# A product-key MoE layer on eight cores: the scatter's moving rows as one contiguous run per token

## The edit

`hit_i`, `hit_p` and with them the masked rows `a_sb` are laid out token by token, the 32 blocks of one token side by side, where before four tokens stood side by side for each block. The moving operand of the scatter is then 32 neighbouring f16 for each of the 4 masks, where it was every fourth f16. In VectorE's three instructions of 128x512 a build, the value of the table is now the same along the innermost axis, and the block numbers are read from every fourth element of `iota`; both had runs of four neighbours. The column rows (`b_sb`, L1049) keep their layout. The numbers that are computed are the same.

```diff
         def a_rows(n, part, g):
-            whole = a_sb[:, n].rearrange("p u (s b i r) -> p u s b i r", s=2, b=BUILD // LANES, r=LANES)
-            return whole[:, :, part, g // LANES, :, g % LANES]
+            at = (part * BUILD + g) * NI
+            return a_sb[:, n, :, at:at + NI]
...
-        hit_i = s.take(BUILD * NI, F16).rearrange("p (b i r) -> p b i r", b=BUILD // LANES, r=LANES)
-        hit_p = s.take(2 * BUILD * NI, F16).rearrange("p (s b i r) -> p s b i r", s=2, b=BUILD // LANES, r=LANES)
+        hit_i = s.take(BUILD * NI, F16).rearrange("p (g i) -> p g i", g=BUILD)
+        hit_p = s.take(2 * BUILD * NI, F16).rearrange("p (s g i) -> p s g i", s=2, g=BUILD)
...
-                def by_lanes(m, count):
-                    part = tab16[:, m, t0:t0 + BUILD].rearrange("p (b r) -> p b r", r=LANES)
-                    return part.unsqueeze(2).to_broadcast([P, BUILD // LANES, count, LANES])
-
-                def counted(count):
-                    return iota[:, 0:count].unsqueeze(1).to_broadcast([P, BUILD // LANES, count, LANES])
-
-                dve.tensor_tensor(hit_i, counted(NI), by_lanes(0, NI), ALU.is_equal).then_inc(sem("build_chain"), 1)
+                in_lanes = [P, BUILD // LANES, P, LANES]
+                second = tab16[:, 1, t0:t0 + BUILD].rearrange("p (b r) -> p b r", r=LANES)
+
+                def by_token(m):
+                    return tab16[:, m, t0:t0 + BUILD].unsqueeze(2).to_broadcast([P, BUILD, NI])
+
+                dve.tensor_tensor(hit_i, iota[:, 0:NI, 0].unsqueeze(1).to_broadcast([P, BUILD, NI]), by_token(0), ALU.is_equal).then_inc(sem("build_chain"), 1)
...
-                    dve.tensor_tensor(hit_p[:, part], hit_i, by_lanes(2 + part, NI), ALU.mult).then_inc(sem("build_chain"), 1)
+                    dve.tensor_tensor(hit_p[:, part], hit_i, by_token(2 + part), ALU.mult).then_inc(sem("build_chain"), 1)
```

More of the change, by code:

```diff
@@ L716, in mask_rows @@
                 for u in range(NQ - ACT_MASKS, NQ):
-                    last = copy(a_sb[:, n % 2, u], hit_p.rearrange("p s b i r -> p (s b i r)"), umask[:, u:u + 1])
+                    last = copy(a_sb[:, n % 2, u], hit_p.rearrange("p s g i -> p (s g i)"), umask[:, u:u + 1])
                 last.then_inc(sem("a_masked"), 1)
@@ L1043, in build @@
                 for part in range(2):
-                    dve.tensor_tensor(hit_p[:, part], hit_i, by_lanes(2 + part, NI), ALU.mult).then_inc(sem("build_chain"), 1)
+                    dve.tensor_tensor(hit_p[:, part], hit_i, by_token(2 + part), ALU.mult).then_inc(sem("build_chain"), 1)
                 dve.wait_ge(sem("build_chain"), 3 * n + 3)
                 for u in range(NQ - ACT_MASKS if n >= ACT_FROM else NQ):
-                    last = dve.tensor_scalar(a_sb[:, n % 2, u], hit_p.rearrange("p s b i r -> p (s b i r)"), umask[:, u:u + 1], None, ALU.mult)
+                    last = dve.tensor_scalar(a_sb[:, n % 2, u], hit_p.rearrange("p s g i -> p (s g i)"), umask[:, u:u + 1], None, ALU.mult)
                 last.then_inc(sem("a_built"), 1)
-                dve.tensor_tensor(b_sb[:, n % 2].rearrange("p (b j r) -> p b j r", b=BUILD // LANES, r=LANES), counted(P),
-                                  by_lanes(1, P), ALU.is_equal).then_inc(sem("b_built"), 1)
+                dve.tensor_tensor(b_sb[:, n % 2].rearrange("p (b j r) -> p b j r", b=BUILD // LANES, r=LANES), iota.unsqueeze(1).to_broadcast(in_lanes),
+                                  second.unsqueeze(2).to_broadcast(in_lanes), ALU.is_equal).then_inc(sem("b_built"), 1)
             def product(k):
```

## The computation

```python
x = x + attn(layernorm(x))                 # linear attention with decay, 512 tokens x 256
q = layernorm(x) @ Wq.T                    # 4 heads, two halves of 64
sx, ix = top_k(sim[0], 8); sy, iy = top_k(sim[1], 8)
scores, pk = top_k(sx[..., :, None] + sy[..., None, :], 8)   # 8 picks per head, 32 per token
indices = ix * 128 + iy                    # of the picks; rows of a table of 4096
w = silu(hidden @ down[indices]) * softmax(scores)
experts = sum(w * up[indices])
x = x + mlp + experts
```

## The kernel as it stood

| | before |
|---|---|
| median of 3 runs | 244.56 us |
| the profiled execution: its own time, its span | 244.88 us, 243.1 us (core 6) |
| cores' spans | 237.3 to 243.1 us |
| PE busy, x matmuls | 210.5 us (87%), 1194 |
| PEld busy | 139.7 us (57%) |
| DVE busy | 172.5 us (71%), 400 instructions |
| ACT busy | 132.1 us (54%) |
| POOL busy | 77.4 us (32%) |
| chain that ended last | PE 52%, DVE 20%, issue 11%, DMA 6% |

### Profiler output for the unedited kernel

One profiled execution on the slowest core, in us unless ns is written; L12 is line 12 of the kernel. 1 busy time (PEld: TensorE's weight loads), 2 busy tenths in 40 slices (PEclk: granted clock), 3 DMA queues, 4 the chain that ended last, 5 costly groups with the idle time before them and its releaser, 6 DMA issues.

```text
span 243.1 us, 3310 instructions; the slowest of 8 cores (237.3 to 243.1 us)
## 1 busy us (share of the span) xinstructions
PE 210.5 (87%) x1194; PEld 139.7 (57%) x1194; DVE 172.5 (71%) x400; ACT 132.1 (54%) x175; POOL 77.4 (32%) x45
## 2 busy tenths in 40 slices
PE   7199729799999990199999999998989969999995
PEld 2178628344444430175766447564658859889884
DVE  2445086469999974648594869999999999996400
ACT  2664405578659893902869778745564354443100
POOL 0320000005834630392110099553430713213300
PEclk9778865788888886558888888888889999999999
DMA  5999980006920011000000000000000000000000
GB/s 148 192 305 346 317 313 12 0 0 218 382 94 1 0 43 43 0 3 0 1 0 4 0 0 0 0 3 1 0 3 0 0 4 0 24 0 22 3 22 22
DMA packets 5648, 15.35 MB, mean 63 GB/s; under 512 B 1088, under 2 KB 3904, under 8 KB 4224
## 3 DMA queue, kind: packets, MB, share of 16 engines
q1 hardware_dynamic: 5360, 14.89, 19.4%
q10 hardware_dynamic: 272, 0.26, 0.3%
HBM read 14.10 MB, written 0.52 MB: 60 GB/s over the span
## 4 chain that ended last, share of the span: by engine, by line
PE 52%; DVE 20%; issue 11%; DMA 6%; SPq 4%; ACT 3%; POOL 1%; DVEq 0%; POOLq 0%
PE psum L325 28%; PE psum L501 10%; DMA zone<-in_wd 6%; PE psum L487 6%; DVE late L1076 4%; PE psum L406 4%; DVE small L1044 2%; PE psum L390 2%; DVE embs L276 2%; DVE small L1036 2%; DVE one_hot L1049 2%; DVE one_hot L1047 2%; PE psum L347 2%; DVE scaled L1076 2%; DVE small L743 1%
## 5 line engine op out<-in xcount | busy, mean ns | idle before, releaser
L325 PE MATMUL psum<-small,embs 128*128 128x512 f16 x192 | 52.4, 437 | 0.0
L1232 POOL TENSOR_TENSOR embs<-scaled,embs 128x1024 f16<-128x1024 f32 x16 | 36.2, 2275 | 32.0 <-ACT embs L529 25.2
L501 PE MATMUL psum<-embs 128*128 128x256 f16 x384 | 44.2, 275 | 2.1 <-POOL embs L276 1.3
L501 PEld LDWEIGHTS psum<-embs 128*128 128x128 f16 x384 | 37.9, 99 | 7.7 <-issue 2.0
L325 PEld LDWEIGHTS psum<-small,embs 128*128 128x128 f16 x192 | 21.0, 109 | 26.6 <-issue 26.5
L487 PE MATMUL psum<-one_hot 128*128 128x128 f16 x256 | 32.7, 297 | 2.7 <-DVEq L1080 1.6
L646 ACT ACTIVATE zone<-psum,small 128x512 f32<-128x512 f32 x32 | 21.5, 683 | 22.9 <-PE psum L325 22.9
L487 PEld LDWEIGHTS psum<-one_hot 128*128 128x128 f16 x256 | 29.3, 116 | 6.5 <-issue 5.2
L529 ACT ACTIVATE embs<-scaled 128x1024 f16<-128x1024 f32 x22 | 23.3, 1058 | 14.4 <-DVE scaled L1076 8.1
L325 PE MATMUL psum<-small,late 128*128 128x512 f16 x96 | 25.4, 436 | 0.0
L325 PE MATMUL psum<-zone 128*128 128x256 f16 x96 | 15.0, 335 | 10.9 <-POOL zone L1236 10.9
(11 more groups left out here) (152 smaller groups left out, 299.0 us busy)
## 6 DMA issues: line engine op xcount, KB each, us to landing
embs<-in_down SPq DMA_DIRECT2D x4, 1024.0 KB, 22.2
embs<-in_up SPq DMA_DIRECT2D x4, 1024.0 KB, 10.5
zone<-in_wg SPq DMA_DIRECT2D x1, 1024.0 KB, 12.0
zone<-in_wu SPq DMA_DIRECT2D x1, 1024.0 KB, 12.9
zone<-in_wd SPq DMA_DIRECT2D x1, 1024.0 KB, 15.8
zone<-in_wq SPq DMA_DIRECT2D x1, 512.0 KB, 11.7
late<-small SPq DMA_DIRECT2D x16, 32.0 KB, 1.9
out<-late SPq DMA_DIRECT2D x4, 128.0 KB, 1.7
```

The lines of the kernel that those rows point to most:

```text
L325: last = pe.matmul(dst, stat(s, k), mov(m, k), start=(n == 0), stop=(n == 3 * ks - 1))
L501: last = pe.matmul(bank(UP_BANK[c % 2])[:, 0:D], g_s[:, c % 2, m, i, :], up_w(w, i), start=(i == 0 and (m, w) == HALVES[0]), stop=(i == NI ...
L1232: pool.tensor_tensor(parts[:, m, 1], scaled[:, m % NSCALED], parts[:, m, 0], ALU.subtract).then_inc(sem("emb_lo"), 1)
```

## Forecast, written ahead of the run

It took VectorE and TensorE to bound the kernel in turns: 244.56 us less 0.8 gained on TensorE plus 2.1 lost on VectorE is 245.9 us. It predicted 245.7 us, range 241.6 to 248.0 us.

## On the chip

Slower: a run takes 0.77% more time than it did.

| | before | after |
|---|---|---|
| median of 18 runs each | 244.32 us | 246.04 us |
| ratio, 95% interval | | 1.0077, 1.0052 to 1.0102 |
| cores' spans, profiled execution | 237.3 to 243.1 us | 240.2 to 245.6 us |
| PE busy | 210.5 us | 202.5 us |
| DVE busy | 172.5 us | 179.0 us |

The change makes the kernel slower by 0.8%. TensorE's busy time falls by 8 us: the scatter's matmuls are busy for 19.1 us where it was 32.7 us, while the up projection's (L501) rise from 44.2 to 47.8 us, part of them at a lower granted clock. VectorE's busy time rises by 6.5 us.

A forecast was written before the change was run, and what follows sets the result against it.

The forecast's parts named there:

- VectorE and TensorE take turns, and VectorE's last build holds a scatter near the end: VectorE nearly always busy from about 153 us, TensorE back to back from 208.9; scatter at 218.15 waits for the last build.
- Each instruction of 128x512 goes from 0.42 to 0.69 us: VectorE's 24 such instructions, slowed by a constant innermost operand: 0.27 us more each, 0.8 us a build.
- Waits for GpSimd swallow the extra work of the builds at 156 and 168 us and part of the next: VectorE: those two builds free, the builds at 194, 202, 212 us keep about 0.5, 0.8, 0.8: 2.1 us lost.
- The load of the strided column rows is the limit of the scatter: TensorE: loads limit the 117.5 ns pair; contiguous moving rows save some 15 ns a pair, 0.24 us a scatter.
- The faster scatters among the z blocks shorten the way to the end: TensorE: a few scatters there lie on the path, with two at the end: about 0.8 us gained together.
- The builds ahead of the first product: VectorE's early builds: no cost was entered; only builds at 156, 168, 194, 202 and 212 us were counted.
- The strongest way to the other side: Scatter: strided moving rows set the 117.5 ns; pair at about 65 ns gives about 241.7 us; faster by over 0.5%: 0.30.

## Review

### Why the prediction was right in its sum and wrong in two of its terms

The main cause of the slowdown is VectorE's share of the change: the three instructions of 128x512 in each build take 0.68 us instead of 0.42 us once the innermost axis of one operand is constant, and VectorE is the engine that holds up the end in the last five builds. From the first product to the one behind the last build the kernel takes 4.2 us more, and the faster scatters give back only the 2.0 us behind it. On two other chips, on both of which the kernel before takes 240.7 us, the two halves were run apart. With the moving rows read as before and only VectorE's instructions changed, the kernel took 245.8 us (ratio 1.020); with only the moving rows contiguous it took 238.6 us (0.989); the whole change took 243.5 us (1.012). In the measurement that is predicted here it was 246.04 against 244.32 us (1.008).

- **VectorE and TensorE take turns, and VectorE's last build holds a scatter near the end: right.** After the change that scatter waits 1.22 us for VectorE at 222.68 us.
- **Each instruction of 128x512 goes from 0.42 to 0.69 us: right.** The median is 686 ns for the comparison and 691 ns for the two products. "VectorE: DVE Perf Modes" in the Trainium skill, section "What auto-detection actually checks", has a 16-bit operation with two inputs run at double rate only where every operand has a step of one; the trace agrees in kind, with 420 ns before and 1.6 times as long, 686 ns, with a step of zero and of four. Which of the two steps is to blame in the comparison no run tells; in the products only the constant operand changed.
- **Waits for GpSimd swallow the extra work of the builds at 156 and 168 us and part of the next, so that five builds cost 2.1 us: wrong.** They cost 4.2 us: 0.85 and 0.97 us in the two builds that were to be free, 0.79 us in the one that was to cost 0.5, and 0.8 us in each of the last two, as predicted. The step took the end of a wait as fixed in time, with the same work behind it. In the last build GpSimd waits for ScalarE and ScalarE for VectorE: GpSimd starts 2.45 us after VectorE's product both before and after, so the wait moves along and stays as long. In the build at 156 us the wait ends at almost the same place (17.5 and 17.6 us behind the first product), but it now stops VectorE in a product that makes `hit_p` and no longer in the masked rows, so 3.3 us of the build lie behind it where it was 2.5 us. In the build at 168 us both happen. The Trainium skill, "SBUF — State Buffer", section "Who interferes with whom", says that a VectorE instruction with two SBUF inputs contends with a GpSimd instruction that reads SBUF; the trace agrees, 2.61 us against 0.68 us undisturbed, and it holds in the slower form of the instruction as well.
- **The load of the strided column rows is the limit of the scatter, so contiguous moving rows give 0.24 us a scatter: wrong.** They gave 0.83 us at a clock of 0.81 and 0.98 us at 1.00. The loads kept their stride, and a pair of load and matmul fell from 117.5 to 65.6 and 56 ns. That the loads were busy for 96% of the time before was read as their being the limit. But they are busy for all of the time after, at almost twice the pace: their records last a median of 113 ns each even now, so they overlap and show no limit. That the pace was the same at both clocks was the useful sign, and it fitted the moving operand just as well. "SBUF — State Buffer" in the Trainium skill, section "Door 1: The DMA port swizzle", gives eight 16-bit elements as the stride that stays free; for TensorE's moving operand the runs disagree, since a stride of four about doubled the time of 128 columns, and the measurement decides.
- **The faster scatters among the z blocks shorten the way to the end: wrong.** TensorE arrives earlier and waits, 1.70 us at 146 us and 5.73 us at 170 us, for copies that ScalarE makes only after VectorE has rescaled a piece of the table. Only the two scatters behind VectorE's last build count: from the product behind that build to the end it was 26.4 us and is 24.4 us.
- **The builds ahead of the first product were left out.** That was luck: on this chip a wait for ScalarE of 1.68 us took up the extra work of two of them. On the other chips, where nearly all cores had a granted clock of 1.00 there, the new form in the first three builds alone cost 1.5 us (mean spans of 236.15 against 234.69 us).

So the sum came out by luck. It was 245.9 us, put on record as 245.7 without a reason for the difference, and 246.04 us was measured (against 244.32 us, where the sum started from 244.56 us), because a loss that was put 2.1 us too low on VectorE stood beside a gain that was put 1.2 us too low on TensorE (2.0 us at the end, where 0.8 us was allowed). The strongest way to the other side that the prediction named, the moving rows as the limit of the scatter, was true in its mechanism; it would have brought 241.7 us only if the gain among the z blocks had reached the end and the builds had cost no more than 2.1 us. It gives about 1% even alone.

What stays open: from the first product on, the two profiles of the first chip differ by 2.1 to 2.5 us a core, and the measured medians by 1.7 us. The two halves of the change were not run apart on that chip; that they act there as on the others rests on the two stretches (4.2 us more, 2.0 us less). And no kernel was made that keeps both, rows in one run per token and VectorE's double rate.

### What to carry to other kernels

A layout has two ends. Before a reader is given contiguous runs, cost the writer's instructions in the new layout, and ask which of the two engines is the one that the end waits for: here the reader gained 0.8 to 1.0 us a scatter and could keep it twice, the writer lost 0.8 us a build and paid it five to seven times. A wait for another engine absorbs extra work only if that engine's start doesn't hang on the engine that is slowed, and only if the slowed engine still meets it at the same instruction; follow its own wait back one or two steps before counting on it. And a weight load whose record fills the pace is not shown to be the limit by that.

### What the runs showed of the hardware

- A matmul with 128 moving columns of f16, every fourth element read, takes 117.5 ns a pair with its load at a granted clock of 0.81 and of 1.00 alike; with runs of 32 neighbours 65.6 and 56 ns, though the stationary operand is still read with the stride. Reading the moving rows with the stride again, and nothing else, brought back the old scatter.
- Around and behind gaps of 2.5 to 5.7 us on TensorE the granted clock in the records after the change was low: 0.63 on average from 170 to 180 us (gap of 5.73 us), 0.50, the level of 1.2 GHz, from 197 to 203 us (3.53 us) and 0.72 from 212 to 218 us (2.48 us), where it was 0.81, 1.00 and 1.00 before. Over the whole span the mean of the cores was 0.83 before and 0.81 after, with TensorE busy for 8 us less.
- VectorE's comparison of 128x512 was stopped by a GpSimd instruction of 2.2 us for 1.93 us in both forms (2.35 and 2.61 us, undisturbed 0.42 and 0.68 us), and which instruction of VectorE's order is stopped decides how much is left behind the wait.
- The same program can have its early stretch bound by different engines on two chips, and on different cores of one: where the clock was 0.81 a wait for ScalarE of up to 1.68 us was there to hide 1.5 us of VectorE's work, where it was 1.00 there was none.
